# First attention of a five-stage kernel: in-place carry, norm on ScalarE, a new order of steps

### What is the reference?

```python
cross = einsum('bnw,hw->bhn', x, k1) + p1
diag  = einsum('bnw,hw->bhn', x, k2)
extra = einsum('bnw,hw->bhn', x, k3)
values = einsum('bnw,hwa->bhna', x, value_weight)
cross, diag, extra, p2e = (exp(clip(z, -20, 20)) for z in (cross, diag, extra, p2))
num = cumsum(cross * values, axis=2) * p2e * extra + values * diag
den = cumsum(cross, axis=2) * p2e * extra + diag
x = layernorm(x + einsum('bhna,hwa->bnw', num / den, output_weight))
# then: top-1 of 8 experts on x; a second attention; top-1 of 8 gated experts; each with a layer norm
```

### What was edited?

The running sum s1 with its own tiles is gone. The cross-scaled values vp of tiles 0 to 2 stay in SBUF for two groups, and so do the four tiles v2 of the gain-scaled values, which ScalarE now writes for all tiles alike. VectorE forms each output from the carry in PSUM and v2; between outputs it adds vp of the tile before into the carry, in place (`back_on`), twice a group. For the last tile GpSimd adds vp of tile 2 to v2 beforehand (`front_three`). GpSimd keeps the three sums that lead to the total `vp_last`, from which TensorE makes the carry. The layer norm is applied by ScalarE, as a scale and a shift of which GpSimd computes the shift. Loads, stores, scatters and the steps of all engines come in another order, over six groups, and all steps are written out.

The core of the diff; of the engines' steps only the new order is shown, the old one stands in the listing above.

```diff
-vp = [sb(f"vp{i}", [P, HA]) for i in range(2)]
-v2 = [sb(f"v2{i}", [P, HA]) for i in range(2)]
-q = sb("q", [P, T, HA])
-s1 = [sb(f"s1{i}", [P, T, HA]) for i in range(2)]
+vp = [sb(f"vp{i}", [P, T - 1, HA]) for i in range(2)]
+vp_last = sb("vp_last", [P, HA])
+v2 = [sb(f"v2{i}", [P, T, HA]) for i in range(2)]
+q = sb("q", [P, T - 2, HA])
...
+shift = sb("shift", [P, T])
...
-def loop(eng, step, own=None, first=-1):
+def loop(eng, step, first=-1):
 
 
     def peeled(k):
-        step(at(k), [0 <= k + 1 - n < NB for n in range(5)])
-
-    for k in range(first, 5):
-        peeled(k)
-    with eng.Fori(0, NB // 2 - 3) as i:
-        if own:
-            own.enter(i, A_OWN)
-        for s in steps(i, 6):
-            step(s.back(), [True] * 5)
-    if own:
-        own.leave(NB // 2 - 3)
-    for k in range(NB - 1, NB + 3):
+        step(at(k), [0 <= k + 1 - n < NB for n in range(6)])
+
+    for k in range(first, NB + 4):
         peeled(k)
 
...
-            nc.tensor.matmul(base_ps[:, 512 * h:512 * h + 512], keep.tri[:], q[:, T - 1, 512 * h:512 * h + 512],
+            nc.tensor.matmul(base_ps[:, 512 * h:512 * h + 512], keep.tri[:], vp_last[:, 512 * h:512 * h + 512],
...
-        def back_turn(s, t):
+        def back_turn(s, t, h):
             pe.wait_ge(sem("o_ready"), 4 * s.b + t + 1)
-            for h in range(2):
-                need(pe, sem("turn_taken"), 8 * s.b + 2 * t + h - 1)
-                for k in range(4):
-                    c = (4 * h + k) * P
-                    mm = nc.tensor.transpose(t_ps[h][:, k * P:(k + 1) * P], o[t % 2][:, c:c + P], keep.ident[:])
-                mm.then_inc(sem("turn_ready"), 1)
+            need(pe, sem("turn_taken"), 8 * s.b + 2 * t + h - 1)
+            for k in range(4):
...
         def step(s, on):
+            if on[4]:
+                back_out(s.back(3), 0)
+                back_out(s.back(3), 1)
+            if on[5]:
+                route_turn(s.back(4))
+            if on[2]:
+                front_values(s.back(), 0, 0)
+            if on[5]:
+                route_logits(s.back(4))
+            if on[4]:
+                back_turn(s.back(3), 2, 0)
+                back_turn(s.back(3), 2, 1)
+            if on[2]:
+                front_values(s.back(), 0, 1)
+            if on[3]:
+                back_base(s.back(2), 0)
+                back_base(s.back(2), 1)
+            if on[4]:
+                back_turn(s.back(3), 3, 0)
+                back_turn(s.back(3), 3, 1)
+            if on[2]:
+                front_values(s.back(), 1, 0)
+                weights_base(s.back())
+                front_values(s.back(), 1, 1)
+            if on[4]:
+                back_out(s.back(3), 2)
+            if on[2]:
+                front_values(s.back(), 2, 0)
+            if on[3]:
+                back_turn(s.back(2), 0, 0)
+            if on[2]:
+                front_values(s.back(), 2, 1)
             if on[1]:
+                front_logits(s)
+            if on[4]:
+                back_out(s.back(3), 3)
+            if on[3]:
+                back_turn(s.back(2), 0, 1)
+            if on[5]:
+                route_count(s.back(4))
             if on[2]:
+                front_values(s.back(), 3, 0)
+            if on[3]:
+                back_turn(s.back(2), 1, 0)
             if on[2]:
+                front_values(s.back(), 3, 1)
             if on[3]:
+                back_turn(s.back(2), 1, 1)
...
-            if t == 0:
-                need(act, sem("o_sum"), 4 * (s.b - 2) + 1)
-            else:
-                need(act, sem("s1_ready"), 3 * s.b + (0, -1, 1)[t - 1])
-            dst = s1[s.par][:, 0, :] if t == 0 else v2[t % 2][:]
+            need(act, sem("o_sum"), 4 * (s.b - 2) + t + 1)
+            dst = v2[s.par][:, t, :]
...
+        def back_apply(s):
+            act.wait_ge(sem("rstd_ready"), s.b + 1)
+            need(act, sem(f"x1_out{s.par}"), 16 * s.half)
+            need(act, sem(f"scat{s.par}"), 16 * T * s.half)
+            for t in range(T):
+                ins = nc.scalar.activation(x1[s.par][:, t, :], xr[:, t, :], ACT.Identity, bias=shift[:, t:t + 1],
+                                           scale=rstd[:, t:t + 1])
+            ins.then_inc(sem("x1_ready"), 1)
 
...
         def step(s, on):
+            if on[3]:
+                front_own(s.back(2), 2, 1)
+            if on[4]:
+                back_turn(s.back(3), 0, 1)
+                back_turn(s.back(3), 1, 0)
+                back_turn(s.back(3), 1, 1)
+            if on[3]:
+                front_own(s.back(2), 3, 0)
+            if on[5]:
+                back_apply(s.back(4))
+                route_turn(s.back(4))
+            if on[3]:
+                front_own(s.back(2), 3, 1)
             if on[2]:
+                front_exp(s.back())
             if on[4]:
+                back_turn(s.back(3), 2, 0)
+                back_turn(s.back(3), 2, 1)
             if on[2]:
+                front_own(s.back(), 0, 0)
+                front_own(s.back(), 0, 1)
+            if on[4]:
+                back_turn(s.back(3), 3, 0)
+            if on[2]:
+                front_own(s.back(), 1, 0)
+                front_own(s.back(), 1, 1)
+            if on[4]:
+                back_turn(s.back(3), 3, 1)
             if on[3]:
+                back_turn(s.back(2), 0, 0)
+            if on[5]:
+                route_exp(s.back(4))
             if on[2]:
+                front_own(s.back(), 2, 0)
...
         def front_sum(s, t):
 
             pool.wait_ge(sem("vp_ready"), 8 * s.b + 2 * t + 2)
-            if t == T - 1:
-                need(pool, sem("base_ready"), 2 * s.b)
             if t >= 2:
                 pool.wait_ge(sem("q_ready"), 3 * s.b + t - 1)
-            nc.gpsimd.tensor_tensor(q[:, t, :], q[:, t - 1, :], vp[t % 2][:], ALU.add
-                                    ).then_inc(sem("q_ready"), 1)
-
-        def front_both(s, t):
-
-            if t == 1:
-                pool.wait_ge(sem("vp_ready"), 8 * s.b + 2)
-            else:
-                pool.wait_ge(sem("q_ready"), 3 * s.b + t - 1)
-            pool.wait_ge(sem("v2_ready"), 8 * s.b + 2 * t + 2)
-            need(pool, sem("o_sum"), 4 * (s.b - 1))
-            nc.gpsimd.tensor_tensor(s1[s.par][:, t, :], q[:, t - 1, :], v2[t % 2][:], ALU.add
-                                    ).then_inc(sem("s1_ready"), 1)
+            before = vp[s.par][:, 0, :] if t == 1 else q[:, t - 2, :]
+            own_t = vp[s.par][:, t, :] if t < T - 1 else vp_last[:]
+            dst = q[:, t - 1, :] if t < T - 1 else vp_last[:]
+            nc.gpsimd.tensor_tensor(dst, before, own_t, ALU.add).then_inc(sem("q_ready"), 1)
+
+        def front_three(s):
+
+            pool.wait_ge(sem("vp_ready"), 8 * s.b + 6)
+            pool.wait_ge(sem("v2_ready"), 8 * s.b + 8)
+            last = v2[s.par][:, T - 1, :]
+            nc.gpsimd.tensor_tensor(last, last, vp[s.par][:, T - 2, :], ALU.add).then_inc(sem("three_ready"), 1)
 
...
-            nc.gpsimd.tensor_tensor(rstd[:], ve[:], keep.minus_half[:], ALU.pow).then_inc(sem("rstd_ready"), 1)
+            nc.gpsimd.tensor_tensor(rstd[:], ve[:], keep.minus_half[:], ALU.pow).then_inc(sem("rstd_raised"), 1)
+            pool.wait_ge(sem("rstd_raised"), s.b + 1)
+            nc.gpsimd.tensor_tensor(shift[:], mv[:, :, 0], rstd[:], ALU.mult).then_inc(sem("rstd_ready"), 1)
 
...
         def step(s, on):
+            if on[4]:
+                back_rstd(s.back(3))
+            if on[2]:
+                front_sum(s.back(), 3)
+            if on[1]:
+                front_gain(s)
+            if on[2]:
+                front_three(s.back())
+            if on[5]:
+                route_scatter(s.back(4), 0)
+                route_scatter(s.back(4), 1)
             if on[4]:
                 route_one(s.back(3))
             if on[1]:
                 front_sum(s, 1)
+            if on[5]:
+                route_scatter(s.back(4), 2)
             if on[1]:
                 front_sum(s, 2)
+            if on[5]:
+                route_scatter(s.back(4), 3)
             if on[0]:
                 front_gap(s.ahead())
...
         def front_values(s, t, h):
-            if t == 0:
-                need(dve, sem("q_ready"), 3 * s.b - 2)
-                need(dve, sem("s1_ready"), 3 * s.b - 2)
-            else:
-                need(dve, sem("q_ready"), 3 * s.b + (0, -1, 1)[t - 1])
-            dst = q[:, 0, :] if t == 0 else vp[t % 2][:]
+            need(dve, sem("q_ready"), 3 * s.b - 3)
+            if t == T - 2 and h == 0:
+                need(dve, sem("three_ready"), s.b - 1)
+            if t == T - 1:
+                need(dve, sem("base_ready"), 2 * s.b)
+            dst = vp[s.par][:, t, :] if t < T - 1 else vp_last[:]
             dve.wait_ge(sem("ez_ready"), s.b + 1)
             dve.wait_ge(sem("v_ready"), 8 * s.b + 2 * t + h + 1)
...
         def back_add(s, t):
+            if t < T - 1:
+                dve.wait_ge(sem("v2_ready"), 8 * s.b + 2 * t + 2)
+            else:
```

(200 more changed lines are left out.)

20 lines of the change are left out of this document (removed).

### Where does the old version spend its time?

One profiled execution on the slowest core, in us unless ns is written; L12 is line 12 of the kernel. 1 busy time (PEld: TensorE's weight loads), 2 busy tenths in 40 slices (PEclk: granted clock), 3 DMA queues, 4 the chain that ended last, 5 costly groups with the idle time before them and its releaser, 6 DMA issues. The chain is left out here.

```text
span 2084.8 us, 47063 instructions
## 1 busy us (share of the span) xinstructions
PE 1813.9 (87%) x15436; PEld 957.1 (46%) x15436; DVE 1395.3 (67%) x4246; ACT 1147.8 (55%) x2868; POOL 895.5 (43%) x1125
## 2 busy tenths in 40 slices
PE   7688788887758848999999999999999999399796
PEld 6356566655545622333333333333333333266554
DVE  4477878787751127778877778887777875233287
ACT  5655555555513423777767777777677767232221
POOL 0667777787750021233334343334434411300176
PEclk9889988889879967999999999999999999699999
DMA  3244323132438822434433443443344343144233
GB/s 103 91 131 152 107 75 114 68 116 75 168 123 236 254 88 81 116 110 125 131 113 101 126 122 115 125 131 107 106 124 122 114 117 79 66 143 169 99 113 99
DMA packets 147334, 247.67 MB, mean 119 GB/s; under 512 B 20868, under 2 KB 49556, under 8 KB 146596
## 3 DMA queue, kind: packets, MB, share of 16 engines
q1 hardware_dynamic: 138068, 220.80, 34.6%
q0 software_dynamic: 9072, 24.41, 4.2%
HBM read 198.16 MB, written 121.96 MB: 154 GB/s over the span
## 5 line engine op out<-in xcount | busy, mean ns | idle before, releaser
L1920 DVE CUSTOM_DVE_ANT_0 c_sums<-c_s,bias 128x512 f32<-128x512 f32 x1024 | 669.6, 686 | 193.6 <-PE c_s L1531 133.6
L1738 ACT ACTIVATE c_pT<-c_u 128x512 f32<-128x512 f32 x1024 | 555.8, 595 | 261.2 <-PE c_u L1549 252.6
L1549 PE MATMUL c_u<-spread_line,c_pick 128*32 128x512 bf16 x4096 | 315.9, 385 | 12.2 <-DMA spread_line<-tops_d 12.0
L1563 PE MATMUL c_o<-c_pT,c_vst 128*32 128x256 f32 x4096 | 311.0, 380 | 2.3 <-ACT c_pT L1738 0.5
L1531 PE MATMUL c_s<-c_kst,c_qst 64*128 64x512 bf16 x1024 | 220.2, 394 | 4.3 <-DVE c_tops L1920 2.1
L1539 PE MATMUL c_u<-c_qst,c_kst 64*128 64x512 bf16 x1024 | 203.3, 378 | 1.0 <-issue 0.8
L550 ACT ACTIVATE v<-a_bank,gain 128x64 f32<-128x64 f32 x768 | 166.0, 341 | 64.1 <-DVE vp L765 63.7
L403 PE MATMUL a_bank<-wv,xT 128*128 128x512 f32 x256 | 159.3, 709 | 17.1 <-ACT v L550 14.6
L1563 PEld LDWEIGHTS c_o<-c_pT,c_vst 128*32 128x32 f32 x4096 | 120.2, 110 | 116.3 <-issue 19.7
L613 POOL TENSOR_TENSOR q<-q,vp 128x1024 f32<-128x1024 f32 x48 | 115.1, 2397 | 104.1 <-DVE vp L765 103.4
L1549 PEld LDWEIGHTS c_u<-spread_line,c_pick 128*32 128x32 bf16 x4096 | 61.7, 94 | 204.9 <-issue 185.0
(11 more groups left out here) (271 smaller groups left out, 2893.1 us busy)
## 6 DMA issues: line engine op xcount, KB each, us to landing
xs_d<-in_zeros SPq DMA_DIRECT2D x16, 2048.0 KB, 10.4
zs_d<-in_zeros SPq DMA_DIRECT2D x16, 2048.0 KB, 10.4
spread_line<-tops_d SPq DMA_DIRECT2D x256, 64.0 KB
parts_d<-c_parts SPq DMA_DIRECT2D x32, 384.0 KB
c_kst<-parts_d SPq DMA_DIRECT2D x256, 48.0 KB
c_qst<-parts_d SPq DMA_DIRECT2D x256, 48.0 KB
d_w<-in_wd SPq DMA_DIRECT2D x24, 384.0 KB, 3.2
b_w<-in_wb SPq DMA_DIRECT2D x24, 321.0 KB, 4.6
```

Source lines behind the costliest of these rows:

```text
L1549: mm = nc.tensor.matmul(u_ps[bank_of(n)][ARRAY * k:ARRAY * (k + 1), :].rearrange("k (t q) -> k t q", t=T), pick[:, c, k, :], line[:, G * j ...
L1563: mm = nc.tensor.matmul(o_ps[ARRAY * i:ARRAY * (i + 1), half * 2 * P:(half + 1) * 2 * P], vst[s.par][:, c, f:f + ARRAY], pT[r % 2][:, i, h ...
L1738: nc.scalar.activation(pT[n // G % 2][:, n % G, :], u_ps[bank_of(n)][:], ACT.Exp).then_inc(sem("exp_done"), 1)
L1920: v.tensor_tensor_reduce(sums[n % 2][:], s_ps[bank_of(n)][:], bias, 1.0, -3.0e38, ALU.add, ALU.max, top_s[j % 2][:, k:k + 1]).then_inc(sem ...
```

### What were the times without the change?

| | |
|---|---|
| time, median of 3 runs | 2088.79 us (2086.67 to 2091.78) |
| profiled execution: its own time / its span | 2086.73 us / 2084.8 us |
| busy over the span: PE / DVE / ACT / POOL | 87% / 67% / 55% / 43% |

### What did the forecast say?

With no engine full, step order and waits between engines were taken to bound the first attention, at 33.3 us a group. Waits falling 2.7 us over 16 groups gave 43 us, for 2046 us, range 2005 to 2092.

### Did it help?

Faster: a run takes 6.3% less time than it did.

The changed kernel takes 1956.49 us (1952.88 to 1958.63) against 2090.17 us for the kernel before on the same chip: a ratio of 0.9366, 95% interval 0.9344 to 0.9388, faster. The profiled execution took 1954.81 us, its span is 1953.0 us.

What follows compares the result with a forecast made beforehand.

Steps and rivals of the forecast that it cites:

- The head scalings: VectorE in the first attention: 2.43 us each, slowed by GpSimd's SBUF work; six microseconds less of it saves 1.5 us a group.
- VectorE's work a group: First attention: PSUM additions +2.4 us, norm applications -1.3, head scalings -1.5, so busy time stays near 27.5 us.
- A sum on the way: GpSimd in the first attention: busy time falls from 39.42 us to some 33 us of a 50 us slice.
- The waits: First attention, VectorE for value products and TensorE for scaled outputs: 2 to 4 of 8 us a group go.
- The reason given: First attention: output turns run a step apart from their sums, alternating with value products, so 2 to 4 us of waits go.
- The order of the steps and the waits between engines set the time: First attention: no engine is full; VectorE waits 4.4 us a group, TensorE 3.8 us.
- the loop is worth nothing: First attention's loop: unrolling it should be worth little; no size given.
- the latency of filling and draining: Start and end of the first attention: hardly moves, as nearly every step's index is only shifted by one.
- ScalarE has room for the norm: First attention: ScalarE takes on about 1.3 us and has room.
- the risk named for the other side: In-place additions lengthen VectorE's carry-to-output chain, making it the pace: 34 us a group, near 2100 us; slower by over 0.3%: 0.20.

### Why was the prediction right in direction and a third of the size?

**The main cause.** The new order of the engines' steps made the gain, and the new data flow (the in-place additions to the carry, which is the running total in PSUM, and two sums fewer on GpSimd) only pays inside it. The new data flow with the old order took 2135 us, 2.5% more than before; the new order with the old GpSimd sums took 2001 us, 3.6% less; both together took 1956 us, 6.3% less. Writing the loop out, alone, changed nothing that can be seen (2083.4 us, ratio 1.0003).

**The size.** Forecast were 2.7 us a group (one of the sixteen sequences), all of it out of waits, and 2046 us in all; measured were 8.9 us a group, 33.7 to 24.8, and 1956 us. Seen from TensorE, some 5 us of these were idle time, 5.9 us a group before and under 1 us after, and 3.8 us were busy time, 27.8 before and 24.0 after. Two terms of the forecast were mis-sized and one was missing.

*The head scalings.* The scaling of each output by its denominator was seen to be slow beside GpSimd's work on SBUF. The step that failed is tying this to the amount of that work: six microseconds less of it were to give 1.5 us a group. Measured: 2.43 to 1.24 us each, 4.8 us a group, and the small slot copy, not counted at all, fell from 1.30 to 0.17 us, another 1.1 us. What counts is when each starts. A scaling with both inputs in SBUF that starts 0.02 us after a sum on GpSimd takes 3.41 us instead of 1.21; one that starts 0.21 us ahead takes 1.35 us, and the sum waits. With the new data flow in the old order GpSimd was a third less busy and a scaling still took 2.06 us. With fills instead of sums in the old order, GpSimd as busy as ever, it took 1.22 us and the kernel 2005.5 us, 78 us less. The new order puts the sum under the two additions that read PSUM and leaves GpSimd waiting during the two scalings that follow. VectorE's work a group was to stay near 27.5 us; it fell from 26.5 to 22.4 us, although the in-place additions took the 2.4 us forecast.

A sum on the way was off too. Six microseconds a group taken from GpSimd are nine of a 50 us slice at 33.3 us a group, which leaves 30 of its 39.4 us and not 33; measured were 24.8 us of GpSimd's work a group before and 19.4 after. The 2046 us did not use it.

*The waits.* Of the 8 us a group that VectorE and TensorE waited for each other, 2 to 4 us were to go, and that was too few. The wait of TensorE's products for scaled outputs, 22.5 us in 200 us, is gone, its weight loads wait 2.2 us for them where they waited 15.4, and VectorE's wait for value products, 26.1 us in 200 us, dropped out. The reason given, an output's turn (its transposition on TensorE) a step away from its sums and between other products, fits the runs only in part. With fills in place of GpSimd's sums in the old order, TensorE's products waited 2.8 us for scaled outputs, so most of this wait goes once the scalings are quick. VectorE still waited 30.3 us for value products there; that wait was 12.7 us in the new order with the old sums, and gone with both changes. One hand-over can weigh more than was thought: with one output's turn put ahead of two output products instead of behind them, TensorE stood 5.8 us a group, VectorE and ScalarE then stood behind TensorE, and the kernel took 2073 us, within 0.2% of the time before.

*The clock.* The forecast had no term for it: it read TensorE's 27 us a group and put its change at nothing. From 100 to 400 us the granted clock was 0.87 of full before, a mean of its two levels of 2.4 and 1.2 GHz, and the carry's products, all of one shape, took 592 to 1061 ns. After, TensorE hardly stood, the clock was 1.00 in every slice of 50 us, and the same products took 592 to 593 ns. For about the same products the busy time fell from 27.8 to 24.0 us a group, a gain no operation count shows. That the clock rose because TensorE's idle time had gone is read from these rows; no run holds one and changes the other. A group now ends at TensorE's pace, 97% busy at full clock.

**What was right.** The order of the steps and the waits between engines set the time, the loop is worth nothing, the latency of filling and draining hardly moved (the first carry at 70.9 before and 67.9 us after), and ScalarE has room for the norm (14.4 us in 200 us, some 1.8 us a group, against 1.3 forecast). Against the risk named for the other side, that the in-place additions make VectorE's chain the pace: in the old order the new data flow did go to 36.1 us a group, but VectorE was busy only 141 of 200 us there, TensorE's weight loads waited 44.8 us for scaled outputs, and no run shows how much of that the in-place additions brought.

**What stays open.** How the 8.9 us split. In the old order, GpSimd's sums cost up to 5.3 us a group (33.3 to 28.0 with fills), but part of that is the clock, which rose from 0.88 to 0.97. In the new order one more sum of GpSimd under the last scalings, 1.7 us of VectorE's time, cost only 0.5 us a group and some 10 us in all; VectorE had 2.4 us of idle time, of which half went. So the parts can't simply be added up. Nor was the norm on ScalarE, or the buffers that live for two groups, tried alone: both are in the new order's 3.6%. Both are in the kernel of 2135 us too, which has the old order and no gain. Which engine's order counts most is not known.

### What carries over to other kernels?

When no engine is full (here the four were busy 57 to 82% of the stretch from 100 to 400 us), price the order of each engine's queue before its work: look for the instruction that waits for a fresh result while finished work stands behind it, and put that work in front. One such move, made backwards, cost 7.2 us a group here. Lay GpSimd's big SBUF sums under VectorE operations that read PSUM, by the timeline, and not just fewer of them. And take TensorE's work at its full clock, from rows at full speed, when you ask how far a stage can fall.

### What did the runs show of the hardware that was not expected?

A very small VectorE operation can wait out most of a sum on GpSimd: the 128x4 copy of slot numbers takes 0.17 us in the changed kernel, where GpSimd stands, and 1.30 us on average in the kernel before. With fills in place of sums on GpSimd, the scalings, which have two SBUF inputs, were free at once (1.22 us), while the norm's application, which reads one tensor and scales it by two columns, went from 0.38 to 0.73 us. So in these runs the kind of GpSimd instruction decided which VectorE operation was held up. The Trainium skill separates two such cases in "SBUF — State Buffer", section "Who interferes with whom": two SBUF inputs contend only with GpSimd's reads, one-input forms in a 2-port mode with GpSimd in general. That the scalings ran free beside fills agrees with the first, at 1.22 us; for the second, no run here shows whether the slot copy and the norm's application were in such a mode.
